# ScalarE runs eight turns ahead of the maxima when it empties a ring of gathered rows

### What does this kernel compute?

```python
def _L3_gnn_ref(feat, efeat, W_msg, b_msg, W_attn, b_attn, src, dst):
    w_m = (efeat @ W_msg + b_msg).reshape(E, in_f, -1)
    w_a = (efeat @ W_attn + b_attn).reshape(E, in_f, -1)
    h_src = feat[src][:, :, None]                 # one row of 16 per edge
    e1 = w_m * h_src
    e2 = w_a * h_src
    seg_max = jax.ops.segment_max(e2, dst, num_segments=N)
    ex = jnp.exp(e2 - seg_max[dst])
    denom = jax.ops.segment_sum(ex, dst, num_segments=N)
    attn = ex / denom[dst]
    ft = jax.ops.segment_sum(e1 * attn, dst, num_segments=N)
    return ft.sum(axis=1)
```

### Which lines change?

Ahead of the loop that mixes emptying and maxima, a loop of eight turns empties the ring and stages the next indices without any step of the maxima. The mixed loop then starts with turn 9 of the ring beside step 0, and is eight turns shorter; the loop of steps without emptying that follows is 40 steps longer (70 of 300 and not 30).

```diff
+AHEAD = 8
...
             stage_first(src_i)
             for part in range(PARTS - 1):
                 empty_part(0, part, src_i)
-            with act.Fori(0, (TURNS - 1) // 2) as it:
+            with act.Fori(0, AHEAD) as it:
+                for part in range(PARTS - 1):
+                    empty_part(it + 1, part, src_i)
+            with act.Fori(0, (TURNS - 1 - AHEAD) // 2) as it:
                 for half in range(2):
                     for part in range(PARTS):
                         step = half * PARTS + part
                         if part < PARTS - 1:
-                            empty_part(it * 2 + (half + 1), part, src_i)
+                            empty_part(it * 2 + (half + 1 + AHEAD), part, src_i)
                         maxima(it * (2 * PARTS) + step, step % 2)
             act.sem_inc(l3_rows, EXTRA)
-            with act.Fori((TURNS - 1) * PARTS // 2, STEPS // 2) as it:
+            with act.Fori((TURNS - 1 - AHEAD) * PARTS // 2, STEPS // 2) as it:
                 for par in range(2):
                     maxima(it * 2 + par, par)
```

### What did one profiled run look like?

The page is one execution under the profiler, slowest core; times in us unless marked ns, Lnnn a source line. Parts: engine busy times, 40 slices in busy tenths (PEclk is TensorE's granted clock), DMA queues, the critical chain, the costliest instruction groups (busy, mean ns, idle before and its releaser), DMA issues. The chain is left out here.

```text
span 5753.1 us, 126215 instructions
## 1 busy us (share of the span) xinstructions
PE 4416.9 (77%) x29811; PEld 3188.6 (55%) x29812; DVE 4334.6 (75%) x7296; ACT 2936.5 (51%) x6356; POOL 3203.2 (56%) x2462
## 2 busy tenths in 40 slices
PE   0248885777748888867886678888887999999994
PEld 0236663666536656645665667677776455555552
DVE  4756662555549999966664788888888899999998
ACT  1436662656513333315663067777776555555552
POOL 2048772666637777736775267777770344444442
PEclk9999996878868888878998899999999999999997
DMA  2434332444423333323333133433442222222221
GB/s 86 168 75 91 93 89 56 119 115 114 116 65 82 78 78 78 79 64 75 89 91 84 40 71 77 78 76 77 77 77 63 64 66 66 65 66 66 66 66 25
DMA packets 386172, 455.76 MB, mean 79 GB/s; under 512 B 150616, under 2 KB 318314, under 8 KB 386001
## 3 DMA queue, kind: packets, MB, share of 16 engines
q1 hardware_dynamic: 315926, 435.08, 27.1%
q0 software_dynamic: 68640, 19.90, 5.2%
q10 hardware_dynamic: 1560, 0.18, 0.0%
HBM read 400.43 MB, written 52.05 MB: 79 GB/s over the span
## 5 line engine op out<-in xcount | busy, mean ns | idle before, releaser
L639 POOL DMA_INDIRECT work<-table,work x990 | 1210.8, 1223 | 839.6 <-issue 506.1
L1670 PE MATMUL bank<-msplit,work 125*128 125x208 bf16 x8910 | 1043.8, 272 | 95.4 <-DVE wide L1011 41.6
L624 POOL DMA_INDIRECT ring<-table,stage x660 | 797.8, 1209 | 408.7 <-issue 269.8
L1670 PEld LDWEIGHTS bank<-msplit,work 125*128 125x128 bf16 x8910 | 824.8, 105 | 154.0 <-DVE wide L1011 43.4
L661 POOL DMA_INDIRECT wide<-x_table,wide x495 | 611.3, 1235 | 322.2 <-issue 136.2
L685 ACT ACTIVATE wide<-wide 125x240 f32 (+2 forms) x715 | 313.3, 447 | 819.0 <-DVE wide L1034 375.3
L1446 DVE TENSOR_TENSOR_SCAN work<-work,carry,bank 128x375 f32<-128x375 f32 x600 | 562.8, 980 | 198.2 <-issue 142.5
L681 POOL TENSOR_TENSOR work<-work 125x768 f32<-125x768 f32 x200 | 364.6, 1823 | 594.0 <-ACT work L897 594.0
L1680 PE MATMUL bank<-wide 125*128 x2700 | 405.0, 199 | 346.0 <-issue 249.9
L1011 DVE TENSOR_TENSOR wide<-bank,work 125x416 f32<-125x416 f32 (+1 forms) x825 | 443.9, 543 | 279.2 <-PE bank L1670 276.7
L1680 PEld LDWEIGHTS bank<-wide 125*128 125x128 bf16 x2700 | 261.7, 100 | 582.2 <-issue 515.6
(11 more groups left out here) (259 smaller groups left out, 8545.3 us busy)
## 6 DMA issues: line engine op xcount, KB each, us to landing
wide<-S_dram SPq DMA_DIRECT2D x240, 480.0 KB, 3.4
work<-pen_dram SPq DMA_DIRECT2D x300, 187.5 KB
work<-key_dram SPq DMA_DIRECT2D x165, 281.2 KB, 4.0
work<-in_dst_flat SPq DMA_DIRECT2D x200, 183.1 KB
work<-ef_parts SPq DMA_DIRECT2D x500, 72.5 KB
S_dram<-work SPq DMA_DIRECT2D x60, 480.0 KB, 2.5
wide<-rel_dram SPq DMA_DIRECT2D x55, 468.8 KB
ef_parts<-wide SPq DMA_DIRECT2D x330, 58.6 KB
```

Source lines behind the costliest of these rows:

```text
L624: pool.indirect_dma_start(out=ring[:, k, 0:width], out_offset=None, in_=source, in_offset=bass.IndirectOffsetOnAxis(ap=stage[:, k:k + 1].b ...
L639: pool.indirect_dma_start(out=tring[par][:, NT + k, :], out_offset=None, in_=source, in_offset=bass.IndirectOffsetOnAxis(ap=tstage[par][:, ...
L1670: ins = mm(bank[:, j % 4, c * 256:c * 256 + UW], oh[par][:, m, (2 * j + c) * P:(2 * j + c) * P + 128], parts[:, q, m, :, :].rearrange("p f ...
```

### How long did it take before?

| | before |
|---|---|
| time, median of 3 runs | 5750.41 us (5749.15 to 5752.19) |
| the profiled execution: its time | 5755.31 us |
| its span | 5753.1 us |
| TensorE matmul busy | 4416.9 us (77%) |
| VectorE busy | 4334.6 us (75%) |
| ScalarE busy | 2936.5 us (51%) |
| GpSimd busy | 3203.2 us (56%) |

### Did it help?

Run time went up by 0.55%.

| | before | after |
|---|---|---|
| time, median of 5 runs | 5751.28 us (5749.15 to 5752.33) | 5780.06 us (5776.48 to 5787.38) |
| the profiled execution: its time | 5755.31 us | 5786.2 us |
| its span | 5753.1 us | 5784.4 us |
| ratio of the times | | 1.0055, 95% interval 1.0041 to 1.0069 |

The change makes the kernel 28.8 us slower by the medians; the two profiled spans differ by 31.3 us. The busy times hardly move (VectorE 4334.6 and 4338.0 us, ScalarE 2936.5 and 2941.6 us, GpSimd 3203.2 and 3204.5 us): none of these engines got more than 5.1 us of work on top, so most of the time has to be a wait. The pages of the profile show what became of GpSimd, in their second part, the busy tenths of the span in 40 slices (144.6 us each in the kernel after).

A forecast was written before the change was run, and what follows sets the result against it. The chain of scan, carry, transposes and copies was taken to pace the maxima, with ScalarE held before step 0 by gathers; some 30 us of delay, less 0 to 2 us returned, gave 5780 us, range 5772 to 5788.

The forecast's parts named there:

- The first step of the argument: Lookup pass: GpSimd idles 105.8 us because ScalarE waits at the first step; the change fills this, but eight turns need longer.
- The sum by the gathers: First mixed turn: gathers 1.516 us apiece make the second part's copy 28.9 us late, the fourth's 30.4 us.
- The delay is kept to the end: Maxima pass: five steps, 18.5 us, exceed a turn's gathers, 18.2 us, so ScalarE waits no more and the delay stays.
- the freed steps: Maxima pass: 40 steps losing their emptying give back 0 to 2 us, as both kinds take 3.70 us a step.
- The way to no loss that the forecast named: Maxima pass: successive steps without emptying run up to 0.75 us faster, repaying 30 us: 5750 us; chance within 0.2% 0.05.
- A low clock of TensorE after its longer idle stretch: TensorE after its idle stretch: a low clock would put the time at the upper side of 5772 to 5788 us.

### Why was the prediction right?

**The main cause.** The kernel is slower because ScalarE, in one stream of instructions, stands ahead of step 0 of the maxima until nine turns and a part of a tenth are gathered. GpSimd starts a gather every 1.51 us, so that the last of these rows are copied only at 3357 us, while VectorE's scan of step 1 is ready from 3331.8 (its start at 3360.16 less its wait). With eight turns the scan of step 1 waited 28.3 us for its carry and the kernel took 28.8 us more (5780.06 and 5751.28); with six turns it took as long as before (5742.54 beside 5744.82), with ten 66.0 us more (5810.79), and with eight turns whose gathers were left out as long as before (5741.33).

**The gap is real, but too short.** The first step of the argument was that GpSimd idles for 105.8 us in the lookup pass and that the change fills this. It does: GpSimd's wait fell to 0.6 us, and ScalarE's waits for gathered rows became 172.3 us in 40 pieces. But the first carry of the kernel before came 141.6 us after the first gather, and less 2.81 us for the landing and 2.25 us from the copy to the carry this is time for 90 gathers of 1.516 us after the first. Six turns of lead need 86 after the first, and the kernel lost nothing that its time shows; eight need 110, which is 20 too many, or 30.3 us, and the first carry came 30.6 us later.

**The sum by the gathers.** The forecast added up the gathers, 1.516 us apiece, to the moments at which ScalarE copies the rows that stand beside the first steps. It had the second and the fourth part of the first turn that is mixed with steps copied at 3360.2 and 3369.3 us; they were copied at 3362.68 and 3371.12. The forecast was thus 2.5 and 1.8 us short in this trace. The run was 1.1 us late before the first gather; a part was taken as copied 2.81 us after the start of its last gather, where the second part, whose last gather started at 3358.89, took 3.79 us; and the pace was 1.519 us and not 1.516, some 0.3 us over 113 gathers: the start at 3354.35 is the 111th, (3354.35 - 3187.24) / 110 = 1.519. That the forecast total, 5780 us, met the median so closely is partly luck, since the five runs after lie 10.9 us apart.

**The delay is kept to the end.** It was argued that five steps of 3.70 us are longer than the 18.2 us of a turn's gathers, so that after the first turn ScalarE waits no more. From 3374 us to the end of the pass (4478) it waited once for rows, 1.2 us. The pass then ran as long as before, 1115.3 us from the first carry to the last scans in place of 1115.8.

**Nothing comes back from the freed steps.** 0 to 2 us were expected of the 40 steps that lose their emptying, because the pace was the same with and without it. In the longer loop of the kernel after it was 54 scans, two to a step, in 100 us in both windows, 3.70 us a step. The way to no loss that the forecast named, steps that run 0.75 us faster when many follow one another, didn't occur.

**The clock.** A low clock of TensorE after its longer idle stretch had been named as the upper side of the range. The granted clock was 0.50 from 3340 to 3357 us, the 1.2 GHz level, while TensorE did nothing, 0.77 from 3357 to 3376 and 1.00 from there. But the pass had started at the low level before the change too, with 0.50 from 3316 to 3332 us: the first four steps, from the first carry to the fifth, took 16.0 us before and 16.4 after. The idle stretch added at most 0.4 us there.

### What carries over to other kernels?

Idle time of one engine is worth filling only as long as the engine that works off the filling has nothing else due: work put ahead of a loop in an in-order stream delays all that stands behind it, so count what fits (here six turns of 18.2 us, not eight; seven were not run) and stop there. A lead is worth something only if somebody waits for what it brings; here ScalarE's waits for rows, 32.8 us before the change, all lay ahead of step 0 and none inside the pass, so even the lead that fits gained nothing. A sweep of the size on both sides of the knee, and one run without the suspected transfers, tell a start-up wait from a cost per turn.

### What did the runs show of the hardware that was not expected?

The lookup pass gets a little slower while GpSimd gathers, and the traces show it in one instruction of VectorE. The one-hot comparisons on bf16 (two per lookup turn, merged in a row) in the kernel before, beside gathers up to 3225.5 us and without them from then on:

```profile
3214.08 1.58 DVE L1387 TENSOR_SCALAR wide<-wide,lows 125x1875 bf16<-125x1875 bf16 x2
3224.69 1.57 DVE L1387 TENSOR_SCALAR wide<-wide,lows 125x1875 bf16<-125x1875 bf16 x2
3236.95 1.32 DVE L1387 TENSOR_SCALAR wide<-wide,lows 125x1875 bf16<-125x1875 bf16 x2
3247.30 1.32 DVE L1387 TENSOR_SCALAR wide<-wide,lows 125x1875 bf16<-125x1875 bf16 x2
```

In the kernel after, where the gathers go on through the pass, six of the eleven pairs take 1.57 to 1.59 us, three 1.42 to 1.45 and one 1.67. One takes 1.32, and there the gather that starts in it is the longer one:

```profile
3203.79 1.32 DVE L1391 TENSOR_SCALAR wide<-wide,lows 125x1875 bf16<-125x1875 bf16 x2
3203.89 1.68 POOL L625 DMA_INDIRECT ring<-table,stage  x1 [0.30 <-issue]
```

A turn of lookups takes 10.61 us with the gathers (3207.25 to 3217.86 before the change) and 10.35 without (3250.81 to 3261.16): the 0.26 us are the difference of the pairs (1.58 and 1.32). The float32 reductions of the pass, 792 ns before and 789 after, aren't touched. Over the eleven lookup turns that is at most 2.9 us. The run without the gathers of the eight turns fits: its last early gather starts at 3225.59, and from 3227.17 on all its pairs take 1.32 us again. What the slower pairs cost the whole kernel no run resolves. The Trainium skill, page "GPSIMD Engine Reference", section "Specifications", says that GpSimd shares its SBUF interfaces with VectorE and collides with VectorE's instructions in a mode that uses two ports or with two SBUF inputs; the pair's 1.32 and 1.58 us and the gather of 1.68 in place of 1.21 us agree with it, though no run here shows the mode itself.
